# Moving two layer norms from the heads of an attention phase into its top-k selection

## What was changed

For phases 1 and 2 (inputs 2 and 3) the statistics move ahead of round 0 of the selection, the normalizing ahead of round 1, the low halves ahead of round 4. ScalarE keeps four affine results at once, two of them in `probs`. TensorE does the 16 transposes after the sixth output head and the key and value projections after the fourth tile's first eight output heads. Input 1 and the second layer norms stay as they were.

```diff
+        LATE = (1, 2)
...
+            def ln_affine_late(m):
+
+                parts = [rl[:, 0, :], rl[:, 1, :], probs[:, 0:S], probs[:, S:2 * S]]
+                act.wait_ge(s["acc_ok"], 4 * H * m)
+                act.wait_ge(s["ph_lo"], 4 * H * (m - 1))
+                for k in range(KT):
+                    act.wait_ge(s["lnT_mm"], KT * m + k + 1)
+                    act.activation(parts[k], LNB[k][:], ACT.Identity, bias=modS[:, 0, k, m:m + 1],
+                                   scale=modS[:, 1, k, m:m + 1]).then_inc(s["ln_aff"], 1)
+                for k in range(KT):
+                    act.wait_ge(s["ln_aff"], KT * m + k + 1)
+                    act.activation(ln_part(m, HI, k), parts[k], ACT.Copy).then_inc(s["ln_hi"], 1)
+
...
-                    if at(h, 5 if ph == 1 else 4):
+                    if ph not in LATE and at(h, 4):
                         ln_sd(ph + 1)
...
                     o_hi(H - 2, g - 1)
-                    ln_affine(ph + 1)
+                    if ph in LATE:
+                        ln_sd(ph + 1)
+                    else:
+                        ln_affine(ph + 1)
...
                 o_hi(H - 1, g)
+                if ph in LATE:
+                    ln_affine_late(ph + 1)
...
+            def ln_lo_late(m):
+
+                parts = [rl[:, 0, :], rl[:, 1, :], probs[:, 0:S], probs[:, S:2 * S]]
+                for k in range(KT):
+                    dve.wait_ge(s["ln_hi"], KT * m + k + 1)
+                    dve.tensor_tensor(ln_part(m, LO, k), parts[k], ln_part(m, HI, k), ALU.subtract).then_inc(s["ln_lo"], 1)
...
-                    stats, norm = ((2, 4), (6, 8)) if ph == 1 else ((2, 3), (5, 6))
+                    stats, norm = ((), ()) if ph in LATE else ((2, 3), (5, 6))
...
-                    ln_lo(ph + 1)
+                    if ph not in LATE:
+                        ln_lo(ph + 1)
...
-                    topk(bi, {2: lambda g=g, o_lo=o_lo: o_lo(H - 1, g)})
+                    midway = {2: lambda g=g, o_lo=o_lo: o_lo(H - 1, g)}
+                    if ph in LATE:
+                        midway[0] = lambda m=ph + 1: [ln_stats(m, t) for t in range(TT)]
+                        midway[1] = lambda m=ph + 1: ln_norm(m, stats=False)
+                        midway[4] = lambda m=ph + 1: ln_lo_late(m)
+                    topk(bi, midway)
...
-                    ln_transpose(ph + 1, ph)
+                    if ph not in LATE:
+                        ln_transpose(ph + 1, ph)
...
                     pv_rows(g)
-                    with pe.Fori(H // 4, H // 2) as h:
-                        out_head(h, False, False, range(3))
-                    if ph + 1 < B:
-                        kv(ph + 1)
+                    if ph in LATE:
+                        for h in range(H // 4, H // 2):
+                            out_head(h, False, False, range(3))
+                            if h == H // 4 + 1:
+                                ln_transpose(ph + 1, ph)
+                    else:
+                        with pe.Fori(H // 4, H // 2) as h:
+                            out_head(h, False, False, range(3))
+                        if ph + 1 < B:
+                            kv(ph + 1)
                     pe.wait_ge(s["o_lo"], H * (bs + 1))
                     out_head(0, True, False, (3,))
                     with pe.Fori(1, H // 2) as h:
                         out_head(h, False, False, (3,))
+                    if ph in LATE:
+                        kv(ph + 1)
```

## What the kernel has to compute

```python
h = layernorm(x) * (1 + ca) + sa                  # per sequence b: "layer norm of input b"
qi, ki, iw = hadamard(h @ wq_idx), hadamard(h @ wk_idx), h @ w_iw
logits = relu(einsum('bthd,bsd->bhts', qi, ki))   # 16 indexer heads
I = where(causal, einsum('bth,bhts->bts', iw, logits), NEG)
vals, idx = top_k(I, 64)                          # "the selection"
q, k, v = h @ wq, h @ wk, h @ wv                  # 16 query heads, one key and value head
p = softmax(q @ k[idx] * hd ** -0.5)
x = x + ga * ((p @ v[idx]) @ wo)
```

## The kernel as it stood

| what | value |
|---|---|
| median of three runs | 1826.45 us |
| the profiled execution, time and span | 1824.8 us, 1822.8 us |
| granted TensorE clock, mean | 0.995 |
| TensorE matmul busy | 1769.0 us, 97% |
| VectorE busy | 1381.7 us, 76% |
| ScalarE busy | 992.6 us, 54% |
| end of phase 2: last scores of the heads to the next phase's first projection | 539 to 594.7 us |
| its 16 transposes of the layer norm (two groups of 1.04 us, the second 0.87 us after the first) | from 539.13 us |
| one output head into one bank there, from start to start | 0.65 us |

### One profiled run, no edit

One profiled execution on the slowest core, in us unless ns is written; L12 is line 12 of the kernel. 1 busy time (PEld: TensorE's weight loads), 2 busy tenths in 40 slices (PEclk: granted clock), 3 DMA queues, 4 the chain that ended last, 5 costly groups with the idle time before them and its releaser, 6 DMA issues. The chain is left out here.

```text
span 1822.8 us, 40059 instructions
## 1 busy us (share of the span) xinstructions
PE 1769.0 (97%) x13200; PEld 1086.1 (60%) x13200; DVE 1381.7 (76%) x2986; ACT 992.6 (54%) x2010; POOL 370.0 (20%) x612
## 2 busy tenths in 40 slices
PE   7998999999999999999999999999999999999998
PEld 3444555555555555546645444878888887884443
DVE  5888887968778787788857555777777777777996
ACT  5535766246661566618844334666666666663332
POOL 0000000000000000001100771332323232224750
PEclk9999999999999999999999999999999999999999
DMA  9941433133331333316628885788888888867983
GB/s 365 398 155 36 109 60 60 44 88 67 58 65 43 85 63 68 79 65 116 113 79 195 300 290 189 261 297 301 287 294 288 299 287 290 305 213 261 303 277 117
DMA packets 277259, 331.34 MB, mean 182 GB/s; under 512 B 194216, under 2 KB 195752, under 8 KB 270000
## 3 DMA queue, kind: packets, MB, share of 16 engines
q1 hardware_dynamic: 253104, 189.66, 36.8%
q0 software_dynamic: 24064, 140.52, 21.5%
HBM read 216.87 MB, written 67.13 MB: 156 GB/s over the span
## 5 line engine op out<-in xcount | busy, mean ns | idle before, releaser
L475 POOL TENSOR_SCALAR erec<-erec 128x1 f32<-128x1 f32 x256 | 49.2, 192 | 854.3 <-DVE erec L961 853.0
L1917 DVE SCALAR_TENSOR_TENSOR wp<-raw,wp 128x2816 f16<-128x2816 f32 (+1 forms) x90 | 199.7, 2219 | 20.7 <-ACT wp L1719 20.7
L662 ACT ACTIVATE probs<-probs,nmx 128x512 f32<-128x512 f32 (+3 forms) x256 | 141.0, 552 | 81.1 <-DVE nmx L977 81.0
L2186 PE MATMUL fb<-tiles,wp 128*128 128x256 f16 (+1 forms) x1728 | 169.5, 255 | 0.0
L1719 ACT ACTIVATE wp<-raw 128x2816 f16<-128x2816 f32 (+1 forms) x90 | 165.5, 1839 | 3.9 <-DMA raw<-in_w13s 3.8
L2202 PE MATMUL fb<-wp,rhp 128*128 128x512 f16 (+3 forms) x864 | 163.9, 343 | 0.0
L2186 PEld LDWEIGHTS fb<-tiles,wp 128*128 128x128 f16 x1728 | 144.7, 98 | 16.1
L1922 DVE SCALAR_TENSOR_TENSOR wp<-raw,wp 128x1536 f16<-128x1536 f32 (+1 forms) x92 | 114.6, 1245 | 48.6 <-ACT wp L1724 48.5
L1778 ACT ACTIVATE rhp<-rhf 128x256 f16<-128x256 f32 (+1 forms) x144 | 54.8, 381 | 174.7 <-DVE rhf L1993 174.7
L887 DVE SCALAR_TENSOR_TENSOR small<-rl,iw,small 128x128 f32<-128x128 f32 x240 | 124.7, 546 | 15.6 <-ACT rl L605 15.6
L1082 PE MATMUL pair<-kiT,qiT 128*128 128x128 f16 (+3 forms) x624 | 107.9, 298 | 15.1 <-ACT rl L605 4.5
(11 more groups left out here) (327 smaller groups left out, 3586.1 us busy)
## 6 DMA issues: line engine op xcount, KB each, us to landing
raw<-in_w13s SPq DMA_DIRECT2D x42, 512.0 KB, 5.4
sorted_scratch<-zrow SPq DMA_DIRECT2D x20, 1024.0 KB, 13.4
tiles<-sorted_scratch SPq DMA_DIRECT2D x32, 512.0 KB, 6.7
expert_scratch<-later SPq DMA_DIRECT2D x32, 512.0 KB, 3.6
raw<-in_w2s SPq DMA_DIRECT2D x44, 256.0 KB, 3.2
xt<-in_x SPq DMA_DIRECT2D x20, 256.0 KB, 5.5
oT<-in_wqi SPq DMA_DIRECT2D x4, 1024.0 KB, 7.8
wo<-in_wmod SPq DMA_DIRECT2D x4, 1024.0 KB, 11.7
```

What stands on the lines that cost most here:

```text
L662: act.activation(probs[:, span(t)], probs[:, span(t)], ACT.Exp, scale=-1.0, bias=nmx[:, t:t + 1], accum_out=esum[:, t:t + 1]).then_inc(s[" ...
L1917: dve.scalar_tensor_tensor(out=wp13[:, slot, LO, 0:width], in0=raw13[:, slot, 0:width], scalar=SW, in1=wp13[:, slot, HI, 0:width], op0=ALU ...
L2186: ins = pe.matmul(HB[u][ct][0:m, g, 0:w], wp13[:, u, a, a0:a0 + m], xT[:, u, c * KT + k, 0:w], start=(n == 0), stop=(n == 11))
```

## Forecast, written ahead of the run

TensorE was taken to set the pace where the change acts. Two phases each starting 4.7 us late, less about 1 to 2 us relief in the heads, gave +8 us on 1826.45: 1834 us, range 1823 to 1842.

## Timing with the edit

About level: a run takes 0.5% more time than it did.

The changed kernel takes 1833.91 us (median of 5 runs, 1832.01 to 1837.03) against 1825.25 us for the kernel before, a ratio of 1.005 with a 95% interval of 1.0039 to 1.0061: 0.5% slower, some 8.7 us. One of the five runs of the kernel before took 2636.15 us, counts as slow and has no part in the ratio; the median of the other four is 1824.35 us, so the loss is 8.7 to 9.6 us. The profiled execution of the changed kernel took 1837.03 us, span 1835.3 us, the slowest of its five runs, so what is counted in it can be more than what is in the median.

What follows compares the result with a forecast made beforehand.

Steps and rivals of the forecast that it cites:

- the norm hardly cost anything in the heads: Heads: moving 3.5 us statistics and 2 us normalizing out frees VectorE time TensorE hardly waits for; gain 0 to 1 us a phase.
- The forecast's way to a faster kernel: Heads and phase ends: each head's whole chain shortens, relief exceeds the listed waits, end waits half as long; 1821 us.
- The wait for the low halves: Phase end, key and value projections: TensorE arrives at about 566.3, low halves end at 569.5; wait 3.3 us.
- for the last scores to be read: Phase end, before the new transposes: TensorE held about 0.5 us until the last scores are read.
- A wait forecast that did not come: Phase end, new transposes: TensorE arrives at about 554.7, normalized rows ready at about 555.4; wait 0.7 us.
- VectorE's longer selection costs nothing by itself: Phase end: VectorE ends its selection some 4 us later but still before TensorE's tail, adding nothing.

## Looking back

### Why the prediction was right: time, direction and main cause, with a wait and a clock loss it did not have

The forecast was 1834 us in a range of 1823 to 1842, within 2%; measured were 1833.91 us, ratio 1.005 (1.0039 to 1.0061). The agreement to a tenth of a microsecond is luck: the forecast started from 1826.45 us, where the median of the four ordinary runs of the kernel before is 1824.35, and terms were missed on both sides. The rise was forecast at 8 us and was 8.7 to 9.6.

**Main cause.** The change puts the layer norm's low halves behind round 3 of the selection in VectorE's program order, and the key and value projections of the next input, which need them, now come to that point first. TensorE, busy 97% of the span and so what sets the time here, waits 2.03 us at the end of phase 1 and 2.25 us at the end of phase 2. The proof is the run in which only the low halves came one round earlier: both waits were gone and the kernel took 1828.33 us, 5.6 less than the changed one. One round later than in the change, the waits were 6.69 and 6.10 us and the kernel took 1846.27 us. A second, smaller cause is that the 16 transposes left their place in front: with statistics and normalizing back beside the heads the kernel took 1831.81 us, and 1827.14 with the transposes put back as well.

**That the norm hardly cost anything in the heads** was right, with the relief at the upper edge of the forecast. It credited 0 to 1 us a phase (its sum took off 1 to 2 for both); measured were 0.9 us in phase 2 and 0.4 in phase 1, the latter only between executions with the same clock there. The reading behind it was too simple. It took TensorE's listed waits for VectorE's split of the query projection, 4.1 us between 200 and 900 us. In the heads of phase 2 that list holds 0.20 us, and the heads became 0.90 shorter. In phase 1 the waits stayed: 4.5 us in all before, 4.3 after. That list also leaves out the first 66 us of phase 1, where single waits for VectorE's splits took 4.29 and 2.42 us, with or without the change. The forecast's way to a faster kernel, 1821 us by a larger relief in the heads (and outside its own range), would by its own figures have needed some 10 us in the heads (4.7 at the ends, 5.4 below the time before); 1.3 came.

**The wait for the low halves** was forecast at 3.3 us a phase and was 2.03 and 2.25. The mechanism was right, the size half too high: the four statistics took 3.2 us and not 3.5, the normalizing 1.8 and not 2.0, and TensorE came later than reckoned, because of the next point.

**A wait missed.** The forecast took the value product of the last head to go without one. The 16 transposes used to stand ahead of the last two value products and gave the transposing DMA of the probabilities 1.7 us more to land. With them moved away that product waited for the DMA, 1.05 us in phase 1 and 0.79 in phase 2 of the changed kernel. The wait is not fixed: in the three other runs with the transposes moved away it was 0.5 to 0.6 us in phase 2 and did not come in phase 1. With the transposes put back in front (and the norms back beside the heads) it was gone. The shorter wait of the same origin, for the last scores to be read, was forecast at 0.5 us and was 0.57 in phase 2; in phase 1 the same matmul lost 0.52 us, for which the trace names no releaser.

**A wait forecast that did not come.** The transposes were to wait 0.7 us for the normalized rows. In phase 2 these were ready at 559.30 and TensorE came at 560.17, held up by the missed wait. The two errors nearly cancel.

**The clock, not forecast.** After the 2.03 us wait in phase 1 the granted clock fell to 0.69 on average, a mix of the levels of 1.2 and 2.4 GHz, and 96 matmuls took 5.67 us instead of 4.04. After 2.25 us in phase 2 it did not fall. With the waits of 6.69 and 6.10 us it fell both times (6.51 and 5.64 us for the 96). Early in phase 1 one wait of 4.28 us, the same in the changed kernel and in the run with the low halves a round earlier, was followed by 0.66 in the one and 0.83 in the other over 10 us, worth 1.6 us. The Trainium skill, page "TensorE: Matmul & The Clock Gate", section "Part 1: The HAM clock gate", says that the gate follows how busy the engine has lately been and that its observation does not start with the kernel, so the same code can meet it at another point. The traces agree: the same code behind the same 4.28 us wait ran at 0.66 and at 0.83.

**That VectorE's longer selection costs nothing by itself** was right. It ended 2.4 us later, counted from the last scores of phase 2 (some 4 were forecast), and VectorE still sat idle 7.54 us for the output projection afterwards. With the selection as long but the low halves earlier, 5.6 us of the loss went.

The forecast had each next phase start 4.7 us late (its named waits of 0.5, 0.7 and 3.3 give 4.5). The sum in the profiled executions: phase 1 heads -0.38; its end +5.74, of which 1.64 is the clock and the rest waits for the low halves (2.03), the transposed probabilities (1.05) and an issue (0.52) with some 0.2 us of pipeline drain at each. Phase 2 heads -0.90; its end +4.12. Phase 3 -0.11 and the prologue -0.12. Together 8.35 us. That this is near the 8.7 between the medians is partly chance: the whole spans of these two executions differ by 12.5 us, 4.2 of them behind the start of phase 4, where no code differs.

What stays open: with only the affine step, the halves and the projections late, no new wait is left in the stage and phase 2 is as long as before (221.41 against 221.42 us), yet the median is 2.4 us above (ratio 1.0014, 1.0005 to 1.0023). That stretch behind phase 4 whose code no run changed took 1017.9 to 1019.2 us in the six other kernels, 1015.0 and 1017.2 in two executions of the kernel before. Writing out the loop alone gave a ratio of 1.0005 (0.9996 to 1.0014), so it is not shown to be the cause; the new place of the projections alone was not measured.

### What to carry to other kernels

Where one engine is full, moving another engine's work out of its neighbourhood gains only what the full engine loses by it. The listed waits held only a part of that here (0.20 us listed, 0.90 gained in phase 2); the distances between starts in heads with and without that work tell it better. Then walk the new order of both engines and ask, at each hand-over, who comes first: here the producer stood one round of 3.7 us too late in its own queue, and moving it up one place gave back 5.6 of the 8.7 us without undoing the change. Work that is moved from in front of a consumer also takes away time in which a DMA could land.

### What the runs showed of the hardware

The price of a short wait of TensorE is not only its length. Behind waits of 6.1 to 6.7 us the clock was lower both times (granted 0.69 and 0.57 over the next 96 matmuls, 1.6 and 2.5 us lost); behind 2.03 us once (0.69, 1.6 us lost), behind 2.25 us not. Behind one and the same wait of 4.28 us in unchanged code the granted clock over 10 us was 0.66 in one execution and 0.83 in another, 1.6 us apart. Also, one and the same stretch of code of about 1016 us took 1015.0 us in one profiled execution and 1017.2 in another of the same kernel, so a difference of 2 us between single traces is no finding.
